# Gate products and output bias moved from GpSimd to VectorE in a two-layer hybrid network

### Which function is being tuned?

```python
# layer 0: x = x + gated_delta_net(norm(x)) + moe64(norm(x)); 32 value heads; 64 experts, 8 per token
xn = _layernorm(x)
x = x + L1_attn(xn) + L1_ffn(xn)
# L1_attn: qkv = xn @ qkv_w + qkv_b; 32 heads of 8; rotary; attention runs over the
#          axis of length 4 at each of 512 positions; ctx @ out_w + out_b
# L1_ffn:  logits = xn @ router_w.T; the best 2 of 8 experts, softmax of the two logits
#          gate = silu(xn @ w1[e]);  value = xn @ w2[e]
#          out = sum over the chosen e of weight[e] * ((gate * value) @ w3[e])
```

### What was edited?

The product of gate and routing weight and the addition of the output bias move from POOL to DVE; POOL keeps the gathers. The norm of the next stage moves from expert 6 to expert 5, and the rows that DVE adds are spread anew over the slots. In the first 16 steps of the second part the empty gate place is counted as filled by the first matmul of `level6_y`, no longer by the transposes of the queries behind it.

```diff
-                return 1 if has_unit(kh, c) else 1 + {QUERIES: 1, QUERIES_T: 1, VALUES0: 2}.get(f, 0)
+                return 1 if has_unit(kh, c) else 1 + {QUERIES: 1, VALUES0: 2}.get(f, 0)
...
             def turn(kh, c, f, src, made, n):
-                m.then_inc(s["filled"], filled(kh, c, f))
+                m.then_inc(s["filled"], 1)
...
             def level6_y(kh, c):
+                empty_gate = not has_unit(kh, c + 1)
...
+                    if n == 0 and empty_gate:
+                        m.then_inc(s["filled"], 1)
...
-BIAS_ROWS = 6
-SLOT_ROWS = ((0, 6, 6, 4, 6, 4, 0, 2), (0, 4, 6, 4, 6, 4, 0, 2), (0, 4, 6, 4, 6, 4, 0, 0), (0,) * E1)
+BIAS_ROWS = (2, 4, 4)
+SLOT_ROWS = ((4, 6, 4, 4, 4, 2, 2, 2), (4, 2, 4, 2, 4, 2, 2, 2), (4, 2, 4, 2, 4, 0, 0, 0), (0,) * E1)
...
-            def weighted(c, e):
-                wait(pool, "gs", c, e + 1)
-                pool.wait_ge(wbc_in[...], 16 * (c + 1))
-                pool.tensor_tensor(gs[e % 2][:, :, :], gs[e % 2][:, :, :], wbc[:, e, :, :], ALU.mult).then_inc(s["gw"], 1)
-            def out_bias(c):
-                wait(pool, "xn1", c, 1)
-                a_ = acc[:, :, c, :]
-                pool.tensor_tensor(a_, a_, outb[:, :].unsqueeze(1).to_broadcast([P, B, D]), ALU.add).then_inc(s["ob"], 1)
             gathers(B * TOPK + RING)
-            pool.wait_ge(w_in, 16 * 8)
             for c in range(NC):
                 for e in range(E1):
-                    weighted(c, e)
-                    if e == 3:
-                        out_bias(c)
-                    gathers(rows_until(c, e) + RING)
+                    wait(pool, "gs", c, e + 1)
+                    gathers((rows_until(c, e) if e < E1 - 1 or c == NC - 1 else rows_until(c + 1, 0)) + RING)
...
             def hidden(c, e):
+                wait(dve, "gs", c, e + 1)
+                dve.wait_ge(wbc_in[...], 16 * (c + 1))
+                dve.tensor_tensor(gs[e % 2][:, :, :], gs[e % 2][:, :, :], wbc[:, e, :, :], ALU.mult).then_inc(s["gw"], 1)
                 wait(dve, "gw", c, e + 1)
...
-                    if e == 6 and c + 1 < NC:
+                    if e == 5 and c + 1 < NC:
                         layernorm(c + 1)
...
                 wait(dve, "moe", c, 1)
+                a_ = acc[:, :, c, :]
+                dve.tensor_tensor(a_, a_, outb[:, :].unsqueeze(1).to_broadcast([P, B, D]), ALU.add).then_inc(s["ob"], 1)
+                wait(dve, "ob", c, 1)
                 wait(dve, "out_ps", c, 1)
                 dve.tensor_tensor(a_, a_, bn(psM[:, :]), ALU.add).then_inc(s["x2"], 1)
```

More of the change, by code:

```diff
@@ L1622 @@
 SPREAD = ((0, 1), (1, 2), (2, 4), (4, 8))
-BIAS_ROWS = 6
-SLOT_ROWS = ((0, 6, 6, 4, 6, 4, 0, 2), (0, 4, 6, 4, 6, 4, 0, 2), (0, 4, 6, 4, 6, 4, 0, 0), (0,) * E1)
+BIAS_ROWS = (2, 4, 4)
+SLOT_ROWS = ((4, 6, 4, 4, 4, 2, 2, 2), (4, 2, 4, 2, 4, 2, 2, 2), (4, 2, 4, 2, 4, 0, 0, 0), (0,) * E1)
 def rows_until(c, e):
-    return B * TOPK + sum(sum(SLOT_ROWS[i]) for i in range(c)) + sum(SLOT_ROWS[c][:e]) + BIAS_ROWS * min(c + 1, NC - 1)
+    return B * TOPK + sum(sum(SLOT_ROWS[i]) for i in range(c)) + sum(SLOT_ROWS[c][:e]) + sum(BIAS_ROWS) * min(c + 1, NC - 1)
 def combine_and_layer1(nc, A, R, routes, xnbuf, ybuf, wdram, out):
@@ L1757, in gathers @@
                 issued[0] = max(issued[0], min(until, ROWS))
-            def weighted(c, e):
-                wait(pool, "gs", c, e + 1)
-                pool.wait_ge(wbc_in[[e0 <= e < e1 for e0, e1 in SPREAD].index(True)], 16 * (c + 1))
-                pool.tensor_tensor(gs[e % 2][:, :, :], gs[e % 2][:, :, :], wbc[:, e, :, :], ALU.mult).then_inc(s["gw"], 1)
-            def out_bias(c):
-                wait(pool, "xn1", c, 1)
-                a_ = acc[:, :, c, :]
-                pool.tensor_tensor(a_, a_, outb[:, :].unsqueeze(1).to_broadcast([P, B, D]), ALU.add).then_inc(s["ob"], 1)
             gathers(B * TOPK + RING)
-            pool.wait_ge(w_in, 16 * 8)
             for c in range(NC):
                 for e in range(E1):
-                    weighted(c, e)
-                    if e == 3:
-                        out_bias(c)
-                    gathers(rows_until(c, e) + RING)
+                    wait(pool, "gs", c, e + 1)
+                    gathers((rows_until(c, e) if e < E1 - 1 or c == NC - 1 else rows_until(c + 1, 0)) + RING)
             for r in range(RING // 2):
@@ L2087, in with_bias @@
                     if b < B - 1 and c + 1 < NC:
-                        rows(BIAS_ROWS // 3)
+                        rows(BIAS_ROWS[b])
             def rotary(c):
@@ L2131, in hidden @@
             def hidden(c, e):
+                wait(dve, "gs", c, e + 1)
+                dve.wait_ge(wbc_in[[e0 <= e < e1 for e0, e1 in SPREAD].index(True)], 16 * (c + 1))
+                dve.tensor_tensor(gs[e % 2][:, :, :], gs[e % 2][:, :, :], wbc[:, e, :, :], ALU.mult).then_inc(s["gw"], 1)
                 wait(dve, "gw", c, e + 1)
@@ L2142, in experts_out @@
                 wait(dve, "down", c, E1)
-                wait(dve, "ob", c, 1)
                 a_ = acc[:, :, c, :]
```

### Where does the old version spend its time?

How to read it: one execution, slowest core, us unless ns; L and a number is a source line. 1 busy time by engine, 2 the same in 40 slices (tenths; PEclk the granted TensorE clock), 3 DMA queues, 4 the chain that set the end, 5 groups by cost and what they waited for, 6 DMA issues and landing times. The chain is left out here.

```text
span 3264.7 us, 129186 instructions
## 1 busy us (share of the span) xinstructions
PE 2828.8 (87%) x52495; PEld 2324.5 (71%) x52496; DVE 2387.5 (73%) x5106; ACT 1765.0 (54%) x5625; POOL 1285.5 (39%) x1156
## 2 busy tenths in 40 slices
PE   2588888888999999999999999999999999657788
PEld 1477677777787888887878787878787878534445
DVE  7467676676777787777787778777877777266776
ACT  1355555554666666666666666666666666311111
POOL 4545455455433333333333433333333333145531
PEclk7799899889999999999999999999999999868889
DMA  4211101010111111111111111011111111432211
GB/s 161 76 42 51 34 24 39 24 28 26 38 34 39 32 39 32 39 32 42 40 42 30 42 29 42 29 42 29 42 29 42 29 42 33 139 132 78 84 58 39
DMA packets 94202, 155.58 MB, mean 48 GB/s; under 512 B 17238, under 2 KB 61829, under 8 KB 92403
## 3 DMA queue, kind: packets, MB, share of 16 engines
q1 hardware_dynamic: 69779, 112.45, 11.5%
q0 software_dynamic: 12288, 24.19, 2.4%
q10 hardware_dynamic: 11520, 10.49, 0.9%
HBM read 115.18 MB, written 41.29 MB: 48 GB/s over the span
## 5 line engine op out<-in xcount | busy, mean ns | idle before, releaser
L1275 DVE SCALAR_TENSOR_TENSOR p_y<-p_xr,p_cw,p_y 128x512 f32<-128x512 f32 x768 | 677.1, 890 | 54.6 <-ACT p_y L1024 34.3
L714 PE MATMUL p_psF<-xnS,p_w_hl 128*128 128x512 f32 x1536 | 446.6, 429 | 26.1 <-PEq L586 21.1
L1082 ACT ACTIVATE p_Xs<-p_psI 128x256 f32<-128x256 f32 (+1 forms) x386 | 160.4, 416 | 567.1 <-PE p_psI L762 445.8
L1501 POOL TENSOR_TENSOR p_E<-p_E,p_sj 128x512 f32<-128x512 f32 x128 | 131.8, 1050 | 795.0 <-DVE p_sj L1302 795.0
L714 PEld LDWEIGHTS p_psF<-xnS,p_w_hl 128*128 128x128 f32 x1536 | 287.7, 201 | 84.5 <-issue 21.6
L771 PE MATMUL p_psI<-p_Xs,p_DTc 32*32 32x32 f32 x16384 | 226.1, 197 | 99.8 <-issue 86.5
L1509 POOL TENSOR_TENSOR p_M<-p_ATc,p_masks 128x512 f32<-128x512 f32 x128 | 172.6, 1354 | 342.0 <-ACT p_ATc L1062 342.0
L1320 DVE TENSOR_TENSOR p_ATP<-p_psF,p_E 128x512 f32<-128x512 f32 x256 | 166.3, 687 | 190.1 <-PE p_psF L749 181.2
L771 PEld LDWEIGHTS p_psI<-p_Xs,p_DTc 32*32 32x32 f32 x16384 | 183.9, 107 | 158.7 <-issue 143.8
L762 PEld LDWEIGHTS p_psI<-p_Dc,p_M 32*32 32x32 f32 x16384 | 176.5, 106 | 139.6 <-issue 132.1
L762 PE MATMUL p_psI<-p_Dc,p_M 32*32 32x32 f32 x16384 | 209.5, 195 | 66.1 <-DVE p_DTc L1338 38.3
(11 more groups left out here) (328 smaller groups left out, 6589.4 us busy)
## 6 DMA issues: line engine op xcount, KB each, us to landing
p_ab<-decays SPq DMA_DIRECT2D x64, 512.0 KB
p_w_raw<-in_w_in SPq DMA_DIRECT2D x17, 768.0 KB
expert_out<-p_ye ACTq DMA_DIRECT2D x80, 128.0 KB
p_wgu<-in_w_gu SPq DMA_DIRECT2D x56, 176.0 KB
expert_in<-p_zero SPq DMA_DIRECT2D x16, 512.0 KB, 9.6
p_xe<-expert_in SPq DMA_DIRECT2D x56, 128.0 KB
p_wd<-in_w_down SPq DMA_DIRECT2D x56, 88.0 KB
p_wout<-in_w_out SPq DMA_DIRECT2D x16, 256.0 KB
```

The costliest lines, as they stand in the source:

```text
L714: m = pe.matmul(b4(psF[f % 2][:, :]), w_hl[:, wp, kt, ty * P:(ty + 1) * P], xnS[:, xp, kt, :].rearrange("p (b t) -> p b t", b=B)[:, :, c * ...
L1082: act.activation(dst, src, ACT.Copy).then_inc(s["xs" if l < 5 else "join_xs"], 1)
L1275: m = dve.scalar_tensor_tensor(y[:, ty, :, :], xr[:, ty, :, tap:tap + P], cw[:, ty, tap:tap + 1], y[:, ty, :, :], ALU.mult, ALU.add)
```

### How long did it take before?

| | |
|---|---|
| median of 3 runs | 3267.84 us (3260.8 to 3270.79) |
| profiled execution | 3266.49 us, span 3264.7 us |
| busy in the span | PE 87%, DVE 73%, ACT 54%, POOL 39% |

### Did it help?

The kernel now needs 2.3% less time.

| | before | after |
|---|---|---|
| median | 3262.87 us (10 runs) | 3189.02 us (9 runs) |
| ratio after / before, 95% interval | | 0.9771 (0.9756 to 0.9787) |
| profiled execution, span | 3266.49, 3264.7 us | 3186.43, 3184.6 us |

The time fell by 2.3%, about 74 us; 27 us had been forecast, from the 3267.84 us known then, and 3222 us was the lowest time in the range. One of the nine runs, at 3329.5 us, was in a slower state of the chip and is left out of the ratio.

The account below looks back on a forecast made before the run. No engine was taken as full in layer 1; DVE and PE wait for each other. From 3268 us, 23 in layer 1 and 6 in the heads give 3239; some comes back: 3241 us, between 3222 and 3258.

Parts of the forecast that it names:

- 6.7 us more DVE work in each stage: Layer 1, each stage: eight products at 0.69 us plus a 1.22 us bias on DVE, taken off the wait that goes.
- 14.8 us of waiting in the second stage; eight us gained: Layer 1, second stage: DVE's 14.8 us wait for POOL goes, less 6.7 us of added DVE work, gaining 8 us.
- 8 in the first stage, 4 in the third, 1 in the last: Layer 1, other stages: assumed gains of 8 us, 4 us (fewer gathers) and 1 us (bias falls into output projection wait).
- About 1 us in each of two stages from the earlier norm: Layer 1: earlier norm removes part of PE's 5.0 us weight-load wait, estimated at about 1 us in each of two stages.
- 6 of 14.4 us in the heads: Heads, first 16 steps: PE waited 14.4 us for ACT's empty gate place; 6 us counted as gain after other waits.
- The strongest way to a slower time: DVE becomes the queue PE's next expert hangs on: three stages 5 us longer each, heads gain nothing, 3283 us; slower: 0.04.

### Why the time fell almost three times as far as forecast

The forecast had the direction and both places right, and their sizes too small: 23 us in layer 1, where the profiles show 53 (316.6 us before, 263.3 after, from the first product of gate and weight to the end), and 6 us in the heads, the 64 steps of the delta net, where the edit there, run alone, gave some 24. A stage below runs from its first product to that of the next stage.

**The main cause.** POOL's product of gate and weight stood in one queue with the gathers of routed rows, 0.95 us each and 0.3 us apart, six to eight of them in a row ahead of the second product of each of the first three stages; DVE, in order, waited for the product, 55.6 us in all, and TensorE for DVE. With the product and the bias moved back to POOL and all else as changed, layer 1 took 309.2 us, DVE waited 62.5 us for POOL, and the kernel's ratio to the one before was 0.989 instead of 0.977. With the products on POOL but no gathers in its queue the wait was 14.3 us and layer 1 took 261.2 us, no more than the changed kernel's 263.3. So the move is worth some 46 us of layer 1, and mainly because it takes the product out of the queue, not because DVE multiplies faster. Whether POOL's queue in another order, products ahead of gathers, would do as well was not run.

**"6.7 us more DVE work in each stage."** This is the step that failed: the forecast took this off the wait that goes. The operations were priced rightly, 26.9 us in all on DVE. But DVE's busy time in the four stages went from 216.6 to 217.5 us, not up by 27; against the kernel with product and bias back on POOL and the same schedule, 212.6 us, it went up by 4.8. In the kernel before, DVE stood still while POOL multiplied, and that time sat in the rows of DVE's own operations as longer durations: a row addition of up to 4.43 us where the usual one takes 0.48. With POOL's products and biases gone some 23 us of that went. 32 products that nobody reads, put on POOL beside the changed kernel, brought such standstill back: 29.3 us more DVE busy time for 44.8 us of POOL work, and 0.5% on the time. So in the three stages with gathers the waits should have been counted almost in full. They were 19.3, 14.8 and 10.9 us, 45.0 together, near the 46 that the move gained. Of the 30 us that the forecast for layer 1 was short, 20 are the 6.7 taken off three times; the rest is the guess for the first stage and the norm, below.

**"14.8 us of waiting in the second stage; eight us gained."** The wait was real and went in full. The stage gained 21.8 us, by the two profiles: the 14.8, 2.0 of DVE busy time, 3.4 of waiting for the output projection (6.0 to 2.6), and 1.6 in small pieces.

**"8 in the first stage, 4 in the third, 1 in the last."** The last gained 2.3 us though 10.6 us of waiting for POOL went from it, since TensorE sets its pace, as forecast. The first and third gained 14.1 and 15.1. Their waits, 19.3 and 10.9 us, were in the trace of the kernel before and had been guessed, not read. Less 6.7 they would have given 12.6 and 4.2: the guess for the third came out as the forecast's own rule would have it, and that rule was the error. That the third stage has fewer gathers helped little, because eight of its sixteen stand together behind its first product.

**"About 1 us in each of two stages from the earlier norm."** It was 7 to 8 us in all, with the new spread of rows: layer 1 took 270.9 us with norm and rows put back, against 263.3, and 309.2 with both as changed and the product on POOL, against 316.6. TensorE's wait for the norm, 12.5 us over three stages before, is not found after. These are single profiles, and two of the same layer 1 differed by 2.9 us; the times of the whole kernel, with ratios of 0.979 and 0.977, do not separate them.

**"6 of 14.4 us in the heads."** An empty gate place is one that is counted as filled in the first 16 steps though it holds nothing. With only its announcement moved, the kernel's ratio was 0.9926 (0.9901 to 0.9951), about 24 us. This term was mis-sized too, and read wrongly: the 14.4 us are TensorE's weight loads and matmuls waiting in the same stretches at that place, 9.0 us in truth. The wait that mattered stood in another row: ACT waited at the empty place 32.6 us in 14 of the first 16 steps (8.0 after the change), and as it runs in order, the copies, the masks and the inverse behind it came later too. POOL's wait for those copies fell by 18.8 us; that the gain runs through them to TensorE's next matmuls follows from the program's order, and no run shows it apart.

**The strongest way to a slower time**, that DVE becomes the queue on which all hang, did not come. In the second stage DVE is busy for 62.9 of 68.7 us, close to it, but TensorE waits for its products only 4.8 us, where it waited 14.8. In the first stage the wait fell less, from 14.1 to 10.9 us.

Not settled: the other 48 steps of the heads, which the change does not touch, were 5.2 us shorter in the profile of the changed kernel than in that of the kernel before. All six profiles with the empty place moved have them shorter, 1866 to 1871 us where the kernel before has 1874.7; but that is one profile, and runs of either kernel differ by as much. TensorE's granted clock rose with the change (0.88 to 0.94 over layer 1), and no run held it fixed, so its share is open. It is not the main cause: with the product on DVE and the old schedule it was 0.91 and layer 1 took 270.9 us; with the product on POOL and the new schedule it was 0.90 and layer 1 took 309.2 us.

### What carries over to other kernels?

Before pricing an operation that moves, look at what stands ahead of it in its queue: a short operation that another engine waits for does not belong behind a row of gathers. Where DVE and POOL both work on SBUF, compare each row's longest duration with its median; where they differ, POOL's work may already be paid for on DVE, and moving it there may cost DVE little: here 4.8 us of busy time for 26.9 us of work, on the same schedule. For an in-order engine that waits at an empty slot, count that engine's own wait and all that follows it, not only the wait of the engine that needs the slot.

### What was unexpected in the hardware?

An operation on POOL stretches DVE's operations with two SBUF operands by up to its own length: four row additions went from 1.67 to 2.85 us beside a 1.27 us product. It goes both ways: in the kernel before a POOL product that began during a 1.76 us addition on DVE took 2.28 us instead of 1.28. DVE's product with an operand in PSUM was not touched; in the kernel before all 32 took between 0.673 and 0.690 us, six of them with POOL computing throughout. Nor were reductions: one of 128x1024 took its usual 1.22 us with POOL multiplying for 1.1 of them. But two tensors are not the whole rule. In the run with the products on POOL and no gathers, four of the norm's operations with one tensor and two columns took 2.38 us instead of 1.38, beside a POOL product of 1.27.
